# A graph-attention layer and a state-space layer on one core: modulation products in eight blocks, batch 2 loaded ahead of w2, other call orders, the last result by halves

## What was changed

The 32 modulation products (16 columns of `NMOD`, two each) go from four blocks to eight of two columns each, spread over the start. SyncE issues the loads of batch 2's xT, its label values and its adj ahead of w2. The order of calls on every engine is another in the prologue, in the turn and in the epilogue. The last batch's result is transposed by row halves into two banks, added and stored in two halves. `result` waits for the copy of y2 as well, since it now can stand elsewhere. Parts of the diff:

```diff
 @block.sync
+            def store_half(t):
+                sp.wait_ge(res_ready, GIVEN + B + t)
+                sp.dma_start(dram["out"][B - 1, t * P:(t + 1) * P], res[:, t]).then_inc(s_out, 16)
...
             value_rows(0)
+            load_xT(2)
             sp.wait_ge(kh_ready, D)
             sp.wait_ge(low["wq"], 1)
             load("w1")
+            copies_of_values(1)
+            value_rows(1)
+            load_adj(2)
...
             load("w2")
-            copies_of_values(1)
-            load_xT(2)
-            value_rows(1)
-            load_adj(2)
             load_x(1)
...
-            for u in range(B - 4, B):
+            for u in range(B - 4, B - 1):
                 store(u)
+            for t in range(NT):
+                store_half(t)
 @block.tensor, prologue
+            rowsums(0)
             key_features()
-            rowsums(0)
             features(0)
-            condition_part(0)
             keys(0)
             keys(1)
             values(0)
+            condition_part(0)
+            modulations(0, 2)
+            values(1)
+            modulations(2, 4)
             queries(0, 0)
             queries(0, 1)
-            modulations(0, NMOD // 4)
             additive(0)
-            values(1)
+            modulations(4, 6)
+            modulations(6, 8)
             scores(0, 0)
-            modulations(NMOD // 4, NMOD // 2)
+            modulations(8, 10)
+            rowsums(1)
+            modulations(10, 12)
             scores(0, 1)
-            rowsums(1)
-            modulations(NMOD // 2, NMOD - 4)
             features(1)
+            condition_part(1)
             prob_transposes(0, 0)
-            condition_part(1)
             own_features(0)
-            modulations(NMOD - 4, NMOD)
+            modulations(12, 14)
+            modulations(14, NMOD)
...
             scores(1, 0)
-            scores(1, 1)
             s5_weights()
             ln_transposes(0, 0)
+            scores(1, 1)
             s5_in(0)
+            s5_out(0)
+            own_features(1)
             prob_transposes(1, 0)
-            own_features(1)
+            s5_transposes(0)
+            prob_transposes(1, 1)
             attend(1, 0)
-            s5_out(0)
-            prob_transposes(1, 1)
-            s5_transposes(0)
             attend(1, 1)
 @block.tensor, turn and end
             scores(ua, 1)
+            s5_out(ub)
             mlp_up(uc, 3)
-            s5_out(ub)
...
             mlp_up(7, 2)
+            mlp_up(7, 3)
             mlp_down(7, 0, None)
-            mlp_up(7, 3)
...
-            mlp_transposes(7)
+            last_transposes()
+            def last_transposes():
+                u = B - 1
+                for t in range(NT):
+                    for k in range(KT):
+                        if t == 0:
+                            pe.wait_ge(ff_copied, KT * (GIVEN + u) + k + 1)
+                        last = pe.transpose(bank((B7, B6)[t], NT, F)[:, t, k * P:(k + 1) * P],
+                                            ffT[:, k, t * P:(t + 1) * P], ident)
+                    last.then_inc(fft_ready, 1)
 @block.vector, prologue
+            bias_rows()
+            dve.memset(kbd[:, 1], 0.0).then_inc(kbd_cleared, 1)
             condition_rows()
-            bias_rows()
...
             aggregate(0, 0)
+            label_counts(2)
+            normalize(0, 0)
+            low_quarter("w1", 0)
             shift(1, 0)
-            normalize(0, 0)
             shift(1, 1)
+            scan(0)
             sums(1, 0)
             sums(1, 1)
-            scan(0)
-            label_counts(2)
             gated(0)
+            s5_residual(0)
...
-            result(7)
+            last_result(0)
+            last_result(1)
+            def last_result(t):
+                u = B - 1
+                dve.wait_ge(fft_ready, u + t + 1)
+                dve.wait_ge(s_out, 16 * (GIVEN + u))
+                dve.tensor_tensor(res[:, t], bank((B7, B6)[t], NT, F)[:, t], y2_kept[:, t], ALU.add).then_inc(res_ready, 1)
```

More of the change, by code:

```diff
@@ L444, in _ @@
             load_x(B - 1)
-            for u in range(B - 4, B):
+            for u in range(B - 4, B - 1):
                 store(u)
-            sp.wait_ge(s_out, 16 * (GIVEN + B))
+            for t in range(NT):
+                store_half(t)
+            sp.wait_ge(s_out, 16 * (GIVEN + B + 1))
         @block.gpsimd
@@ L546, in turn @@
                 x_parts(un)
+                skip_term(ub)
                 value_blocks(ua)
-                take_gate(uc)
-                skip_term(ub)
                 probabilities(ua, 0)
                 probabilities(ua, 1)
+                take_gate(uc)
                 rstd_of(ub, 1)
@@ L616, in _ @@
             label_weights(0)
+            input_scales()
             key_blocks(0)
-            input_scales()
+            label_weights(1)
             value_blocks(0)
             probabilities(0, 0)
-            label_weights(1)
             probabilities(0, 1)
             take_s5_params(0)
+            take_mlp_params(0)
+            x_parts(2)
+            rstd_of(0, 0)
+            take_gate(0)
+            skip_term(0)
             value_blocks(1)
             low_quarter("w2", 0)
-            rstd_of(0, 0)
+            probabilities(1, 0)
+            probabilities(1, 1)
             label_weights(2)
[L628 to L635, removed]
             rstd_of(0, 1)
@@ L639, in _ @@
             skip_term(1)
+            low_quarter("w2", 1)
+            x_parts(3)
+            low_quarter("w2", 2)
             low_quarter("w2", 3)
-            x_parts(3)
+            value_blocks(2)
             probabilities(2, 0)
+            rstd_of(1, 1)
+            probabilities(2, 1)
             take_mlp_params(1)
-            probabilities(2, 1)
-            rstd_of(1, 1)
-            value_blocks(2)
             all_turns(turn)
@@ L649, in _ @@
             take_s5_params(6)
+            take_gate(5)
             label_weights(7)
             rstd_of(6, 0)
+            skip_term(6)
             value_blocks(7)
-            skip_term(6)
-            take_gate(5)
             probabilities(7, 0)
             probabilities(7, 1)
+            rstd_of(6, 1)
+            take_mlp_params(7)
             take_s5_params(7)
-            rstd_of(6, 1)
             rstd_of(7, 0)
-            take_mlp_params(7)
+            take_gate(6)
             skip_term(7)
             rstd_of(7, 1)
-            take_gate(6)
             take_gate(7)
@@ L766, in turn @@
                 gelus(uc, 1)
+                additive(ua)
                 queries(ua, 1)
-                additive(ua)
                 gelus(uc, 2)
@@ L773, in turn @@
                 gelus(uc, 3)
+                load_gelu_table(ub)
                 transposed(ua, 0)
+                label_float(un)
                 transposed(ua, 1)
                 mlp_output(uc)
-                load_gelu_table(ub)
                 mlp_input(ub)
-                label_float(un)
             def high_part(name):
@@ L818, in _ @@
             tokens_high(0)
+            act.dma_start(lbias[:], dram["lbias"].broadcast_to([P, L + 1])).then_inc(s_small, 16)
             high_part("wself")
-            act.dma_start(lbias[:], dram["lbias"].broadcast_to([P, L + 1])).then_inc(s_small, 16)
             act.dma_start(small[:], dram["small"]).then_inc(s_small, 16)
+            high_part("wq")
             own_keys()
+            label_float(0)
+            keys(0)
+            keys(1)
             act.dma_start(bout_rows[:], dram["bout"].broadcast_to([GR, D * F])).then_inc(s_bout, 16)
-            keys(0)
+            act.dma_start(cri[:], dram["c_ri"]).then_inc(s_cri, 16)
+            turn_tables()
             features_high(0)
-            high_part("wq")
-            keys(1)
             tokens_high(1)
-            act.dma_start(cri[:], dram["c_ri"]).then_inc(s_cri, 16)
+            act.dma_start(bri[:], dram["b_ri"]).then_inc(s_bri, 16)
             features_full(0)
-            label_float(0)
-            turn_tables()
-            act.dma_start(bri[:], dram["b_ri"]).then_inc(s_bri, 16)
             queries(0, 0)
@@ L836, in _ @@
             queries(0, 1)
+            load_gelu_table(0)
+            label_float(1)
             exponentials(0, 0)
-            label_float(1)
             exponentials(0, 1)
+            tokens_high(2)
+            features_high(1)
             transposed(0, 0)
-            features_high(1)
+            high_quarter("w1", 0)
+            high_quarter("w1", 1)
             features_full(1)
-            high_quarter("w1", 0)
             transposed(0, 1)
-            tokens_high(2)
-            high_quarter("w1", 1)
+            queries(1, 0)
+            queries(1, 1)
+            additive(1)
             high_quarter("w1", 2)
-            queries(1, 0)
             high_quarter("w1", 3)
-            queries(1, 1)
+            s5_input(0)
             high_quarter("w2", 0)
-            additive(1)
             s5_weights()
+            high_quarter("w2", 1)
```

(177 more changed lines are left out.)

## The program it belongs to

```python
B, N, F, D, H, M, L, S = 8, 256, 256, 2, 16, 20, 11, 64
def gat(v, q, adj):                        # per batch, all float32
    sf = concat([v, where(v.sum(-1) == 0, 0, q)]) @ W_self.T + b_self
    out = sf
    for d in range(2):                     # mask, or its transpose; first 20 neighbours
        A = adj if d == 0 else swap(adj); A = A[:, :, :M]
        qh, kh = heads(sf @ Wq[d].T + bq[d]), heads(sf[:, :M] @ Wk[d].T + bk[d])
        aff = where(A.sum(-1) > 0, qh @ kh.T / 4, -9e15) + (A @ w_bias + b_bias)
        out += heads(softmax(aff) @ sf[:, :M]) @ Wout[d] + bout[d]
    return v + relu(out)
def s5_and_mlp(y, t):
    shift_a, scale_a, gate_a, shift_f, scale_f, gate_f = split(t @ Wm + bm)
    u = ln(y) * (1 + scale_a) + shift_a
    y = y + gate_a * s5(u)                 # x_k = A x_(k-1) + B u_k, out = 2 Re(C x) + D u
    scale_c, shift_c = split(t @ Wc + bc)
    m = (ln(y) * (1 + scale_c) + shift_c) * (1 + scale_f) + shift_f
    return y + gate_f * (gelu(m @ W1 + b1) @ W2 + b2)
```

## Where the time went without the edit

| what | value |
|---|---|
| median of 3 runs | 267.61 us (267.44 to 268.66) |
| profiled execution | 267.07 us, span 265.2 us |
| mean granted TensorE clock | 0.987 |
| TensorE busy | 242.2 us (91%), 1854 matmuls |
| VectorE busy | 201.6 us (76%) |
| ScalarE busy | 169.1 us (64%) |
| GpSimd busy | 106.0 us (40%) |
| chain that ended last | PE 65%, DVE 11%, ACT 7%, DMA 5%, SPq 5%, POOL 4% |

### One profiled run, no edit

The page is one execution under the profiler, slowest core; times in us unless marked ns, Lnnn a source line. Parts: engine busy times, 40 slices in busy tenths (PEclk is TensorE's granted clock), DMA queues, the critical chain, the costliest instruction groups (busy, mean ns, idle before and its releaser), DMA issues.

```text
span 265.2 us, 5136 instructions
## 1 busy us (share of the span) xinstructions
PE 242.2 (91%) x1854; PEld 228.4 (86%) x1854; DVE 201.6 (76%) x430; ACT 169.1 (64%) x314; POOL 106.0 (40%) x178
## 2 busy tenths in 40 slices
PE   2879989577899999999999999999999999898894
PEld 1668888556699999999999999999999999798793
DVE  0688958897879968996899679967996799667331
ACT  1256537451597668776877687768777757573571
POOL 5776480566313740464046414641464404311000
PEclk9999999959999999999999999999999999999999
DMA  7988295323422032222422142213300200010101
GB/s 208 402 296 313 43 315 157 104 50 83 117 51 67 20 103 68 64 58 67 110 43 72 58 117 44 71 44 121 86 1 8 75 0 1 2 40 2 41 2 40
DMA packets 21979, 23.65 MB, mean 89 GB/s; under 512 B 12657, under 2 KB 17266, under 8 KB 21570
## 3 DMA queue, kind: packets, MB, share of 16 engines
q1 hardware_dynamic: 20992, 22.34, 28.4%
q10 hardware_dynamic: 962, 0.98, 1.4%
HBM read 18.30 MB, written 4.72 MB: 87 GB/s over the span
## 4 chain that ended last, share of the span: by engine, by line
PE 65%; DVE 11%; ACT 7%; DMA 5%; SPq 5%; POOL 4%; issue 3%; ACTq 0%; DVEq 0%
PE ps L924 12%; PE ps L925 12%; PE ps L926 12%; PE ps L1050 6%; PE ps L1008 5%; DMA xT<-in_xT 3%; PE ps L1021 3%; PE ps L1063 3%; SPq L365 2%; PE ps L1072 2%; PE ps L1080 2%; DMA const<-in_const 2%; PE ps L1128 2%; PE ps L1006 1%; PE ps L941 1%
## 5 line engine op out<-in xcount | busy, mean ns | idle before, releaser
L924 PE MATMUL ps<-gl_h,w_h 128*128 128x256 f32 x128 | 38.5, 300 | 0.7 <-DVE gl_l L1475 0.7
L924 PE MATMUL ps<-m_h,w_h 128*128 128x256 f32 x128 | 37.0, 289 | 0.0
L741 ACT ACTIVATE late<-ps,small 128x256 f32<-128x256 f32 x64 | 26.9, 473 | 14.9 <-PE ps L926 14.9
L926 PE MATMUL ps<-gl_h,w_l 128*128 128x256 f32 x128 | 36.2, 283 | 0.0
L925 PE MATMUL ps<-gl_l,w_h 128*128 128x256 f32 x128 | 36.1, 282 | 0.0
L926 PE MATMUL ps<-m_h,w_l 128*128 128x256 f32 x128 | 35.7, 279 | 0.0
L925 PE MATMUL ps<-m_l,w_h 128*128 128x256 f32 x128 | 35.7, 279 | 0.0
L503 POOL TENSOR_TENSOR soft<-soft,srec 128x640 f32<-128x640 f32 x16 | 21.7, 1356 | 18.9 <-DVE srec L1404 18.9
L1475 DVE TENSOR_TENSOR gl_l<-late,gl_h 128x512 fp32r<-128x512 f32 x32 | 22.5, 706 | 6.2 <-ACT gl_h L744 6.1
L924 PEld LDWEIGHTS ps<-gl_h,w_h 128*128 128x128 f32 x128 | 24.4, 190 | 1.9 <-issue 1.1
L925 PEld LDWEIGHTS ps<-gl_l,w_h 128*128 128x128 f32 x128 | 24.4, 191 | 0.1
(11 more groups left out here) (206 smaller groups left out, 712.8 us busy)
## 6 DMA issues: line engine op xcount, KB each, us to landing
adj<-in_adj SPq DMA_DIRECT2D x8, 440.0 KB, 3.6
vo<-label_values SPq DMA_DIRECT2D x8, 320.0 KB
xT<-in_xT SPq DMA_DIRECT2D x8, 256.0 KB, 2.8
late<-in_wmod SPq DMA_DIRECT2D x1, 2048.0 KB, 9.2
x<-in_x SPq DMA_DIRECT2D x8, 256.0 KB, 3.6
stage<-in_w SPq DMA_DIRECT2D x2, 1024.0 KB, 6.3
out<-res SPq DMA_DIRECT2D x8, 256.0 KB, 3.3
vo_rows<-vo SPq DMA_DIRECT2D x32, 56.0 KB, 2.0
```

The source lines that it names most:

```text
L741: act.activation(gl[:, k], bank((PROB, B7)[q % 2], 2, N)[:, k % 2], ACT.Gelu_apprx_tanh, bias=b12[:, k:k + 1]).then_inc(gelu_s, 1)
L924: pe.matmul(out, wh, xh, start=first, stop=False, skip_group_check=True)
L926: return pe.matmul(out, wl, xh, start=False, stop=last, skip_group_check=True)
```

## A guess before measuring

TensorE, fully busy, bounds the steady stage, and VectorE, busy 9.45 of 10 us, feeds the prologue's waits. Prologue 2.5 plus end 0.3 make 2.8 us, so 267.6 becomes 264.8 us, 8 times in 10 between 262.2 and 267.4.

## On the chip

Change in run time: -0.83%.

The kernel after the change takes 265.81 us (median of 20 runs, 264.66 to 268.66). The kernel before, timed beside it, takes 269.15 us (20 runs, 266.52 to 272.49). The ratio is 0.9917, with a 95% interval of 0.9889 to 0.9945. On the 267.61 us of the first three runs that is 265.4 us, 2.2 us less. Executions of either kernel that were disturbed are left out of the ratios, and the profiled execution of before (267.07 us) is one of its shorter ones, so two profiles cannot simply be subtracted here.

A forecast was written before the change was run, and what follows sets the result against it.

The forecast's parts named there:

- the first step: Whole kernel: the steady stage can give nothing back, so any gain must come from the prologue and the last batch.
- the stretch after 50 us: Prologue, 50 to 60 us: better overlap of batches 0 and 1 takes back about 2.5 of 8.2 us.
- Modulation blocks: Prologue: 1.85 us in four blocks or eight; first may wait up to 1.2 us for weights, about given back by VectorE.
- Loads of batch 2: Prologue, adverse case: earlier loads push w2 behind its first use; with queries held by modulation, 269.0 us; slower chance 0.12.
- Steady stage and end: Steady stage: no gain, TensorE busy 20.00 of 20 us; end: halves hide about 0.35 us of the last result's 0.69.

The follow-up runs named there:

- the second measurement: The whole change timed again beside its parts on the same chip, against the kernel before: 265.78 us, ratio 0.988 (0.9837 to 0.9923).

## Afterwards

### Why the prediction was right in the sum and wrong on the place

- **Forecast and result.** Forecast was 264.8 us from 267.6, 2.8 us less; measured is a ratio of 0.9917 (0.9889 to 0.9945), 2.2 us less, with a median of 265.81 us over 20 runs. Sign and size held, and so did the first step, that the gain must come from the prologue and the last batch.
- **Where the gain comes from.** The main cause is the new order of calls in the prologue, on all engines together. Alone, with turn and epilogue as before, it gave a ratio of 0.9888 (0.9846 to 0.993); the new turn alone gave 0.999 and the new epilogue alone 0.9975, both within their intervals of no change. In the traces the gain lies between batch 2's queries and the first turn: 200 matmuls take 26.10 and 26.11 us in two profiles with the old prologue, 24.39 us in two with the whole change and 24.45 us with the new prologue alone. TensorE takes the last two calls of the MLP's first layer ahead of the first one of its second layer. One of them runs where it used to wait for VectorE's scan of batch 1 (0.24 us), and the wait for the low part of a gelu (0.41 us) is gone. TensorE has no idle time left, where it had 0.7 us, and is busy for 24.39 us with the same matmuls instead of 25.40.
- **The sum.** 26.10 − 24.39 = 1.7 us, and 0.4 us behind the first turn's start (168.44 us to the end before, 168.05 after): 2.1 us in the traces. The first ratio makes it 2.2 us (of 267.61). The ratio of the second measurement, 0.988 (0.9837 to 0.9923), makes it 3.2 us (of 268.89), and that of the new prologue alone 3.0 us. Before batch 2's queries nothing was gained in the profiles: they start at 70.66, 71.87, 71.84 and 74.73 us in four with the old prologue, at 71.76, 71.65 and 72.68 us in three with the new. This scatter is larger than the effect, so up to about 1 us more may have been gained there on average, and whether it was stays open.
- **The order is one piece.** TensorE's new order at the end of the prologue, put alone into the kernel before, gave 0.9981 (0.9935 to 1.0028), with a new wait of 1.48 us for VectorE. Taken back alone out of the new kernel, it gave 1.0054, with a wait of 2.95 us for GpSimd. The gain needs the engines' orders to be changed together. All engines' new orders at the end of the prologue, without those at its start, were not tried.
- **The step that failed: the stretch after 50 us.** The prediction took 2.5 us back there, of 3.6 us idle, 3.1 us of clock and a wait of 1.5 us. The 3.1 us were too many already: the clock was low in idle time too. From 54 to 60 us it stood at 0.50 with TensorE busy for 4.62 us, which makes about 2.3 us, an estimate, beside the 3.6 us idle. TensorE's work between 50 and 60 us fell from 6.36 to 4.13 us, since the shorter waits (1.67, 1.35 and 1.49 us) were replaced by one of 4.64 us for batch 0's scan. VectorE stayed the limit at 9.67 us busy of 10. The granted clock moved from 0.69 to 0.84 in that window, but from 0.97 to 0.82 in the next ten microseconds. The Trainium skill, in TensorE: Matmul & The Clock Gate, Part 1, says that the default state is throttled and that activity releases the throttle; the trace agrees, as the clock fell in that wait of 4.64 us, to 0.50 from 57 us. Nothing was kept there. That the number came out near 2.8 us is luck: the 1.7 us came from a stretch at full clock 20 us later, which the prediction did not look at.
- **Modulation blocks.** The cost of up to 1.2 us for weights that had not landed did not occur: they were issued at 11.78 us instead of 13.43, so they had landed at 21.3 us, ahead of the first block at 22.00. What the prediction missed is what the blocks are good for. It counted them as 1.85 us of work wherever they stand, which is the time of one block of 16 matmul instructions, of four such before. With them alone back in four blocks at the old places, TensorE idled 1.87 and 1.41 us in a run of 272.77 us, the granted clock was 0.60 between 30 and 40 us, and the kernel took 272.86 us in the median of ten runs; the four shortest alone give a ratio to before of 1.0035 (0.9979 to 1.009), against 0.988 with the blocks. The fillers are no guarantee of the clock. With all eight in place and only TensorE's later calls in the old order, it was 0.66 between 40 and 50 us in one profile, and the kernel before had 1.00 from 30 to 50 us with four blocks, and had neither of those two waits. Whether the number of blocks or their places matters was not tried.
- **Loads of batch 2.** The prediction feared that they delay w2. The reverse counts: with the loads alone in the old order the kernel took 272.18 us (ratio 1.0118, 1.0073 to 1.0163), because ScalarE waited 5.70 us for batch 2's xT ahead of work that TensorE needed.
- **Steady stage and end.** The steady stage gave nearly nothing, as forecast: a turn went from 26.61 to about 26.56 us. The halves of the last result shorten the end from 3.3 to 3.1 us against a forecast of about 0.35 us (0.3 in the sum), but the new epilogue alone leaves the time from the first turn on at 168.42 us, so that is not to be seen in the total.

### What to carry to other kernels

When call orders of several engines change together, cut the span at the same two calls of the limiting engine in both traces and compare the stretches: here that found 1.7 us that repeated to 0.06 us, while the runs themselves spread by 6 us. Small independent products are fillers: count what they fill and what clock they hold up, not only what they take. And an in-order engine that rounds a prefetched tile early makes that load urgent, so the order of loads and the order of calls have to move as one.

### What the runs showed of the hardware

The first rise of TensorE's clock moves from run to run, and the granted clock of the profile does not show it: it reads 1.00 between 10 and 20 us in both profiles below. The timelines of TensorE show it in the time from matmul to matmul of the same kind, first the kernel before, then the same prologue in the run with the new epilogue:

```profile
13.38 0.28 PE L941 MATMUL ps<-x_l,ones_r 128*128 128x256 f32 x1
13.50 0.28 PE L941 MATMUL ps<-x_h,ones_r 128*128 128x256 f32 x1
13.61 0.28 PE L941 MATMUL ps<-x_l,ones_r 128*128 128x256 f32 x1
```

```profile
13.66 0.41 PE L947 MATMUL ps<-x_l,ones_r 128*128 128x256 f32 x1
13.87 0.41 PE L947 MATMUL ps<-x_h,ones_r 128*128 128x256 f32 x1
14.09 0.41 PE L947 MATMUL ps<-x_l,ones_r 128*128 128x256 f32 x1
```

They follow each other after 0.12 us in the one and 0.21 us in the other, and the 16 such matmuls up to `condition_part(0)` take 1.97 and 3.55 us. This is one reason why the profiled execution of before was a short one, and it may be one why it stands 1.0 us of span above the profile after, and not 2.2. The Trainium skill, in TensorE: Matmul & The Clock Gate, "Wait — 56ns, not 53.3ns?", gives N / 1.2 GHz between matmuls of N columns in the slow state and N / 2.4 GHz + 2.5 ns in the fast one; for 256 columns that is, as an estimate, 213 and 109 ns, and the traces show 213 and 117, which is what counts here.

A busy TensorE is no sign of a full clock: it was busy for all of the 12 us from 34 to 46 us at a granted clock of 0.50, after an idle wait of 1.4 us, with matmuls of 8 columns in half of that time.
